# The gated-recurrence mixer of an audio tower layer, written out in three overlapped stages

**Profile.** How to read it: one execution, slowest core, us unless ns; L and a number is a source line. 1 busy time by engine, 2 the same in 40 slices (tenths; PEclk the granted TensorE clock), 3 DMA queues, 4 the chain that set the end, 5 groups by cost and what they waited for, 6 DMA issues and landing times.

```text
span 1493.9 us, 25808 instructions
## 1 busy us (share of the span) xinstructions
PE 1386.6 (93%) x6752; PEld 1031.4 (69%) x6752; DVE 1036.1 (69%) x2303; ACT 994.1 (67%) x2004; POOL 658.2 (44%) x637
## 2 busy tenths in 40 slices
PE   6668999999999999999999999999989999999993
PEld 3334555555555558788888888888868888888873
DVE  2660556766675778777777877878767777777782
ACT  3225767766766655557777777777757777777762
POOL 4231014234314353001446466666666666666662
PEclk8775799999999999999999999999999999999997
DMA  2005667766768721432434345444444444444412
GB/s 53 21 5 198 218 202 248 245 200 229 267 208 285 239 75 50 138 98 64 121 94 124 97 118 151 136 135 135 135 116 135 135 135 135 136 135 141 137 24 52
DMA packets 179625, 207.87 MB, mean 139 GB/s; under 512 B 13041, under 2 KB 143088, under 8 KB 179440
## 3 DMA queue, kind: packets, MB, share of 16 engines
q1 hardware_dynamic: 158640, 191.98, 40.2%
q0 software_dynamic: 20928, 15.22, 6.2%
HBM read 135.55 MB, written 73.13 MB: 140 GB/s over the span
## 4 chain that ended last, share of the span: by engine, by line
PE 77%; DVE 10%; issue 4%; ACT 3%; POOL 2%; DMA 1%; POOLq 0%; DVEq 0%; SPq 0%; ACTq 0%
PE bank L1000 12%; PE bank L1002 11%; PE bank L1001 11%; PE bank L953 7%; PE bank L941 6%; PE bank L1019 5%; PE bank L1020 5%; PE bank L1021 5%; PE bank L925 4%; PE bank L934 2%; DVE same L1553 2%; PE bank L882 2%; POOL rstd L657 1%; PE bank L883 1%; DVE bank L1586 1%
## 5 line engine op out<-in xcount | busy, mean ns | idle before, releaser
L1212 ACT CAST g_hi<-bank 128x512 fp32r<-128x512 f32 (+2 forms) x415 | 240.2, 579 | 231.7 <-DVE bank L1586 227.2
L1542 DVE TENSOR_TENSOR g_lo<-bank,g_hi 128x512 fp32r<-128x512 f32 (+2 forms) x415 | 281.5, 678 | 148.1 <-ACT g_hi L1212 143.7
L1586 DVE TENSOR_TENSOR bank<-act_a,bank 128x512 f32<-128x512 f32 (+2 forms) x415 | 282.4, 680 | 20.2 <-PE bank L1002 8.2
L1237 ACT ACTIVATE act_a<-bank 128x512 f32<-128x512 f32 (+2 forms) x415 | 245.5, 592 | 14.9 <-PE bank L1002 9.5
L758 POOL DMA_INDIRECT token_sums<-y_rows,row_id x124 | 193.1, 1557 | 73.6 <-issue 37.5
L1002 PE MATMUL bank<-x_hi,lo_hnT 128*128 128x512 f32 (+1 forms) x550 | 217.5, 395 | 0.0
L1019 PE MATMUL bank<-g_hi,hi 128*128 128x512 f32 (+3 forms) x495 | 177.0, 358 | 9.1 <-DVE g_lo L1542 9.1
L1020 PE MATMUL bank<-g_lo,hi 128*128 128x512 f32 (+3 forms) x495 | 175.0, 353 | 0.0
L1021 PE MATMUL bank<-g_hi,lo 128*128 128x512 f32 (+3 forms) x495 | 174.3, 352 | 0.0
L1430 DVE CUSTOM_DVE_ANT_0 score<-bank,pos_in 128x374 f32<-128x374 f32 x192 | 104.4, 544 | 100.0 <-PE bank L925 61.6
L698 POOL TENSOR_TENSOR lo<-raw,hi 128x768 fp32r<-128x768 f32 (+2 forms) x120 | 153.6, 1371 | 28.3 <-ACT hi L1154 28.3
(11 more groups left out here) (247 smaller groups left out, 2952.5 us busy)
## 6 DMA issues: line engine op xcount, KB each, us to landing
raw<-in_ffn_w SPq DMA_DIRECT2D x78, 682.5 KB
pos_scores<-pos_out SPq DMA_DIRECT2D x64, 768.0 KB, 3.8
pos_in<-pos_scores SPq DMA_DIRECT2D x192, 187.0 KB, 3.2
raw<-in_ffn_w SPq DMA_DIRECT2D x39, 640.0 KB
xe<-dispatched_x SPq DMA_DIRECT2D x23, 288.0 KB, 2.8
dispatched_x<-pad_rows SPq DMA_DIRECT2D x16, 144.0 KB, 1.9
xe<-dispatched_x SPq DMA_DIRECT2D x16, 144.0 KB, 2.2
token_sums<-y_rows,row_id POOLq DMA_INDIRECT x124, 5.1
```

Source lines behind the costliest of these rows:

```text
L1212: nc.scalar.copy(g_hi[0:rows, buf, 0:w], bank[3 + buf][0:rows, 0:w]).then_inc(g_hi_ready, 1)
L1237: f(act_a[0:rows, buf, 0:w], bank[buf][0:rows, 0:w], ACT.Silu).then_inc(silu_ready, 1)
L1542: v.tensor_tensor(g_lo[0:rows, buf, 0:w], bank[3 + buf][0:rows, 0:w], g_hi[0:rows, buf, 0:w].bitcast(F32), ALU.subtract).then_inc(g_lo_rea ...
L1586: v.tensor_tensor(bank[3 + buf][0:rows, 0:w], act_a[0:rows, buf, 0:w], bank[3 + buf][0:rows, 0:w], ALU.mult).then_inc(product_ready, 1)
```

**Old kernel.**

| what | value |
| --- | --- |
| time, median of 3 | 1499.38 us (1495.34 to 1499.81) |
| the profiled execution's own time | 1495.69 us |
| its span | 1493.9 us |
| PE busy | 1386.6 us (93%) |
| DVE busy | 1036.1 us (69%) |
| ACT busy | 994.1 us (67%) |
| POOL busy | 658.2 us (44%) |
| mean granted TensorE clock | 0.956 of full |

**Reference program.**

```python
def conv(W, b):                       # K = 2 taps
    return x[:, :-1] @ W[:, :, 0].T + x[:, 1:] @ W[:, :, 1].T + b
z, f, o = tanh(conv(W_z, b_z)), sigmoid(conv(W_f, b_f)), sigmoid(conv(W_o, b_o))
c = f * c + (1 - f) * z               # scan over the 374 time steps
h = o * c
# then
x1 = layernorm(h)                     # no weight, no bias, eps = 1e-5
hn = layernorm(x1) * ln_w + ln_b      # input of q, k, v
h  = h + (x1 + attention(hn) @ Wo.T + bo)
h  = h + moe(layernorm(h))            # shared expert and top 4 of 16 experts
```

**Patch.** All loops over the batches of the mixer are written out. x, its transpose, the gates and h get two buffers each (the gates lie in a region that attention uses later), and h's transposes alternate between two PSUM banks. Conv and gates run two batches ahead of the norms, and the scan of `b + 1` stands between the statistics and the normalisations of `b`. The variance is taken once: with v the variance of h, the first norm's scale is (v + eps)^-0.5, and the two norms together are scaled by (v (1 + eps) + eps^2)^-0.5. So `n2` is made from h in one step, and h + x1 is made as h * (rstd + 1) - mean * rstd. The preparation of the attention weights is cut into eight parts, one per turn, which share bank 7.

```diff
 def pool_mixer(b):
-    inverse_root(2 * b)
-    inverse_root(2 * b + 1)
+    pw(var_ready, b + 1)
+    step.did(g.tensor_scalar_add(vareps[:, 0, :], mv[:, :, 1], EPS))
+    step.did(g.tensor_scalar(vareps[:, 1, :], mv[:, :, 1], 1.0 + EPS, EPS * EPS, ALU.mult, ALU.add))
+    step.settle()
+    g.tensor_tensor(rstd[:, :, :], vareps[:, :, :], minus_half[:, :, :], ALU.pow).then_inc(rstd_ready, 1)
+    pw(rstd_ready, b + 1)
+    pw(hx_ready, b)
+    g.tensor_scalar_add(rstd_1[:, :], rstd[:, 0, :], 1.0).then_inc(scales_ready, 1)
+    g.tensor_tensor(mean_rstd[:, :], mv[:, :, 0], rstd[:, 0, :], ALU.mult).then_inc(scales_ready, 1)
     pw(hx_ready, b + 1)
     ... # HX = hx_part + bo_row
 # TensorE
-pe_gates(0)
-pe_attention_setup()
+for b in range(2):
+    pe_x(b)
+    pe_gates(b)
+for b in range(B):
+    pe_h(b)
+    if b + 2 < B:
+        pe_x(b + 2)
+    if b > 0:
+        pe_n2(b - 1)
+    if b + 2 < B:
+        pe_gates(b + 2)
+    pe_attention_setup(b)
 pe.wait_ge(setup_sb, 10)
-with pe.Fori(0, B - 1) as b:
-    pe_h(b)
-    pe_gates(b + 1)
-    pe_n2(b)
-pe_h(B - 1)
 # ScalarE
-act_gates(0)
-act_attention_setup()
-with act.Fori(0, B - 1) as b:
-    act_gates(b + 1)
-    act_hn(b)
+for b in range(2):
+    act_x(b)
+    act_gates(b)
+for b in range(B):
+    if b + 2 < B:
+        act_x(b + 2)
+    if b > 0:
+        act_hn(b - 1)
+    if b + 2 < B:
+        act_gates(b + 2)
+    act_attention_setup(b)
 # VectorE
 def dve_norms(b):
-    dve.wait_ge(h_ps, b + 1)
-    norm_stats(h_rows)
-    normalise(x1, h_rows, 2 * b, None)
-    step.settle()
-    norm_stats(x1_rows)
-    wait(dve, hx_done, b)
-    v.tensor_tensor(hx_part[:, :], bank[4][:, 0:TP], x1[:, :, :].rearrange("p t d -> p (t d)"), ALU.add).then_inc(hx_ready, 1)
     wait(dve, n2_ps, b)
-    normalise(n2, x1_rows, 2 * b + 1, n2_ready)
+    normalise(n2, h_rows(b), 1, b, n2_ready)
+    dve.wait_ge(scales_ready, 2 * b + 2)
+    wait(dve, hx_done, b)
+    for t, src in enumerate(h_rows(b)):
+        ins = v.tensor_scalar(hx_part[:, t * D:(t + 1) * D], src, rstd_1[:, t:t + 1], mean_rstd[:, t:t + 1],
+                              ALU.mult, ALU.subtract)
+    ins.then_inc(hx_ready, 1)
-with dve.Fori(0, B - 1) as b:
-    dve_norms(b)
-    dve_scan(b + 1)
-dve_norms(B - 1)
+for b in range(B):
+    dve.wait_ge(h_ps, b + 1)
+    norm_stats(h_rows(b))
+    if b + 1 < B:
+        dve_scan(b + 1)
+    dve_norms(b)
```

More of the change, by code:

```diff
@@ L234, in build @@
         dump_rows = sb("dump_rows", [P, NT * TOPK])
-        minus_half = sb("minus_half", [P, NT])
+        minus_half = sb("minus_half", [P, 2, NT])
         pad_rows = sb("pad_rows", [P, 4, ROW])
@@ L267, in build @@
         p_stack = sb("p_stack", [P, NPAIR, 512], F32R)
-        x_in = early([P, NT, D])
-        xT = early([P, T_IN + 1])
-        gates = early([P, 3, T])
         fz = early([P, T])
         cell = early([P, T])
-        hT = early([P, TP])
+        hT = [early([P, TP]) for _ in range(2)]
+        x_in = [early([P, NT, D]) for _ in range(2)]
+        xT = [early([P, T_IN + 1]) for _ in range(2)]
         stats = sb("stats", [P, NT, 6])
+        mean_rstd, rstd_1 = sb("mean_rstd", [P, NT]), sb("rstd_1", [P, NT])
         mv = sb("mv", [P, NT, 2])
-        vareps = sb("vareps", [P, NT])
-        rstd = sb("rstd", [P, NT])
-        x1 = sb("x1", [P, NT, D])
+        vareps = sb("vareps", [P, 2, NT])
+        rstd = sb("rstd", [P, 2, NT])
         n2 = sb("n2", [P, NT, D])
@@ L371, in build @@
         yT = over("wT", 0, "yT", [P, 2, PT])
+        gates = [over("pos_in", i * 3 * TP, f"gates{i}", [P, 3, T]) for i in range(2)]
         H2_flat = H2[:, :, :].rearrange("p b d -> p (b d)")
@@ L381, in build @@
         setup_ps, setup_sb = sem("setup_ps"), sem("setup_sb")
-        x_loaded = sem("x_loaded")
         xT_ps, xT_sb = sem("xT_ps"), sem("xT_sb")
+        x_loaded = [sem(f"x_loaded{i}") for i in range(2)]
         conv_ps, conv_sb = sem("conv_ps"), sem("conv_sb")
         hT_ready, h_ps = sem("hT_ready"), sem("h_ps")
-        var_ready, rstd_ready = sem("var_ready"), sem("rstd_ready")
+        var_ready, rstd_ready, scales_ready = sem("var_ready"), sem("rstd_ready"), sem("scales_ready")
         n2_ready, n2_ps, hn_ready = sem("n2_ready"), sem("n2_ps"), sem("hn_ready")
@@ L438, in load_x @@
             def load_x(b):
[L439 to L444, removed]
+                wait(sp, xT_ps, b - 1)
+                sp.dma_start(x_in[b % 2][:, 0:NT - 1, :], a["x"][b, 0:(NT - 1) * P, :].rearrange(
+                    "(t p) d -> p t d", p=P)).then_inc(x_loaded[b % 2], 16)
+                sp.dma_start(x_in[b % 2][0:X_LAST, NT - 1, :], a["x"][b, (NT - 1) * P:T_IN, :]).then_inc(x_loaded[b % 2], 16)
+            for b in range(2):
+                load_x(b)
             for i, n in enumerate(COLUMNS):
@@ L457, in _ @@
             sp.dma_start(sum_dram[NTILES * P:NTILES * P + PT, :].rearrange("(t p) d -> p t d", p=P), pad_rows[:, :, 0:D]).then_inc(zeroed, 16)
-            with sp.Fori(1, B) as b:
+            for b in range(2, B):
                 load_x(b)
@@ L636, in _ @@
             step.did(g.iota(ids_f[:], pattern=[[P, NT]], base=0, channel_multiplier=1, allow_small_or_imprecise_dtypes=True))
-            step.did(g.memset(minus_half[:], -0.5))
+            step.did(g.memset(minus_half[:, :, :], -0.5))
             step.did(g.memset(before[:], 0.0))
-            step.did(g.memset(hT[:, T:TP], 0.0))
+            for i in range(2):
+                step.did(g.memset(hT[i][:, T:TP], 0.0))
             step.did(g.memset(probs[:, :, T:TP], 0.0))
@@ L649, in _ @@
             step.settle()
-            g.memset(vareps[:], 1.0).then_inc(consts_ready, 1)
+            g.memset(vareps[:, :, :], 1.0).then_inc(consts_ready, 1)
             def inverse_root(n):
                 pw(var_ready, n + 1)
-                step.did(g.tensor_scalar_add(vareps[:], mv[:, :, 1], EPS))
+                step.did(g.tensor_scalar_add(vareps[:, 0, :], mv[:, :, 1], EPS))
                 step.settle()
-                g.tensor_tensor(rstd[:], vareps[:], minus_half[:], ALU.pow).then_inc(rstd_ready, 1)
+                g.tensor_tensor(rstd[:, 0, :], vareps[:, 0, :], minus_half[:, 0, :], ALU.pow).then_inc(rstd_ready, 1)
             def pool_mixer(b):
-                inverse_root(2 * b)
-                inverse_root(2 * b + 1)
+                pw(var_ready, b + 1)
+                step.did(g.tensor_scalar_add(vareps[:, 0, :], mv[:, :, 1], EPS))
+                step.did(g.tensor_scalar(vareps[:, 1, :], mv[:, :, 1], 1.0 + EPS, EPS * EPS, ALU.mult, ALU.add))
[5 more added lines that the diff above has]
+                g.tensor_tensor(mean_rstd[:, :], mv[:, :, 0], rstd[:, 0, :], ALU.mult).then_inc(scales_ready, 1)
                 pw(hx_ready, b + 1)
-                g.tensor_tensor(HX[:, bass.ds(b, 1), :].rearrange("p o (t d) -> p (o t) d", d=D),
+                g.tensor_tensor(HX[:, b, :].rearrange("p (t d) -> p t d", d=D),
                                 hx_part[:].rearrange("p (t d) -> p t d", d=D),
@@ L673, in _ @@
             pw(weights_in, 16 * WEIGHTS_IN)
-            split(t_ready, 1, t_k, hi_k, lo_k, 512)
             def copy_hn(b):
@@ L680, in copy_hn @@
                 g.tensor_copy(hnb[:, :], hnT[:, bass.ds(b * TP, TP)]).then_inc(hnb_ready, 1)
-            PER = 2
-            with pool.Fori(0, B - 1) as b:
-                step.enter(b, PER)
+            for b in range(B - 1):
+                if b == 4:
+                    split(t_ready, 1, t_k, hi_k, lo_k, 512)
                 pool_mixer(b)
-            step.leave(B - 1, PER)
             def diag(b, h):
@@ L712, in pool_body @@
                 if prev:
-                    inverse_root(2 * B + b - 1)
+                    inverse_root(B + b - 1)
                 heads = list(range(NH - 3 if att else NH)) if nxt else []
@@ L807, in _ @@
                     ins.then_inc(setup_ps, 1)
[L809 to L818, removed]
-                ins.then_inc(setup_ps, 1)
[L821 to L827, removed]
@@ L829, in pe_gates, with pe_attention_setup @@
-            def pe_gates(b):
-                pe.wait_ge(x_loaded, 32 * b + 32)
+            mi = bank[7]
+            square = [att_raw[:, n, :] for n in range(5)]
+            def pe_attention_setup(part):
+                if part == 0:
+                    pe.wait_ge(weights_in, 16 * WEIGHTS_IN)
+                    pe.wait_ge(consts_ready, 1)
+                if part < 2:
+                    wait(pe, setup_sb, 2 + part)
+                    for n, w in enumerate(square[4 * part:4 * part + 4]):
+                        ins = tr(mi[:, n * P:(n + 1) * P], w, ident[:])
+                elif part == 2:
+                    pe.wait_ge(setup_sb, 4)
+                    for t in range(4):
+                        rows = P if t < 3 else NPOS - 3 * P
+                        ins = tr(mi[:, t * P:t * P + rows], pos_raw[0:rows, t, :], ident[0:rows, 0:rows])
+                elif part == 3:
+                    pe.wait_ge(setup_sb, 5)
```

(99 more changed lines are left out.)

**Estimate beforehand.** TensorE was taken to bound the mixer after the change; 32 us from batch 7 starting earlier and some 2 us from shorter last norms gave 1499.4 - 34 = 1465 us, 8 times in 10 between 1451 and 1480 us.

**Outcome.** Change in run time: -2.4%.

The changed kernel takes 1462.31 us (median of 4, 1461.29 to 1464.48) where the kernel before takes 1499.58 us in the same comparison: a ratio of 0.976, 95% interval 0.9739 to 0.9781, so 37 us less. The profiled execution took 1463.13 us, its span is 1461.1 us, 32.8 us shorter than the span of before.

What follows compares the result with a forecast made beforehand.

Steps and rivals of the forecast that it cites:

- the mixer was one serial chain and lay on the path to the end: Mixer: each batch runs serially from h's transposes to the next scan, 10.87 us a turn, and attention begins only afterwards.
- the preparation would no longer stand ahead of batch 0: Mixer start: without the weight preparation in front, batch 0 should start about 5 us earlier, near 22 us.
- TensorE would set the new turn, at 7.3 us,: Mixer turns: TensorE becomes the bound at 7.3 us a turn, taken between 6.5 us at full and 8.5 us at mixed clock.
- the 6.5 us that I had estimated at full clock: Mixer turn: TensorE's estimated time at full clock, including gaps and a part of the weight preparation.
- VectorE's 6.82 us in ten: Mixer: VectorE's busy time before, from which savings and +0.7 us for the addition gave about 5.3 us after.
- the shorter norms of the last batch would give back 2 us: Mixer end: shorter norms of the last batch save some 2 us more before attention's spread matmuls.
- Six turns of 7.3 us and a last one of 4.5 us: Mixer turns: from a start near 22 us they put batch 7 at about 71 us instead of 103, saving 32 us.
- The way to the other side: Mixer: TensorE stays at clock 0.50, turns take about 12 us, kernel ends at about 1504 us; chance of slower 0.02.

**Why the prediction was right in its sum and wrong about the bound.**

The kernel went from 1499.6 us to 1462.3 us, a ratio of 0.976; forecast were 1465 us and 1451 to 1480 us.

**The main cause.** Attention gets under way only when the mixer's last batches are through, and a turn of the mixer (from h's transposes of one batch to those of the next) fell from 10.87 us to 6.13 us: 33.2 us over seven turns. The first spread matmul (q times `spread_q_hi`), taken as the start of attention, came 35.9 us earlier (113.28 to 77.38 us), of 37 us measured. Two parts of the change do most of this, each worth about the same. In the changed kernel VectorE's scan runs beside GpSimd's power and is off the ring; put back behind the norms, it makes attention start 13.2 us later than with the change (1474.8 us). With the second variance put back, and its second power and normalisation, attention starts 13.1 us later (1473.0 us). One variance alone, in the kernel before, brought 12.6 us (1484.6 us), so it is worth about the same with the rest of the change and without it. The preparation of the attention weights in parts is the third: put back in front of the turns it costs 15.3 us (1474.3 us). These steps are not shares of a sum, for the preparation put back this way is slower than it was before: about 14 us instead of 10.5, from its first transpose to those of batch 0. What the double buffers and the gates two batches ahead give by themselves was not separated.

**That the mixer was one serial chain and lay on the path to the end** was right. The mixer's gain arrived at the end of the kernel: in the two profiles the span is 32.8 us shorter, 3.1 us less than the start of attention moved, and those 3.1 us lie within the spread of the untouched rest (1378.9 to 1384.4 us in five other kernels).

**That the preparation would no longer stand ahead of batch 0** and the start would be 5 us earlier was right in kind; it was 3.7 us (27.07 to 23.34 us), since conv and gates of batch 1 stand there now.

**That TensorE would set the new turn, at 7.3 us,** is the step that failed. I took TensorE's busy time at a mixed clock and compared it only with VectorE's busy time. The clock was 1.00 from 30 to 60 us, and TensorE was busy 26.0 us of these 30, which is 5.5 us in 6.35; the 6.5 us that I had estimated at full clock were 1 us too long. It was not the bound: with the power on GpSimd taken over 3 columns instead of 6 and TensorE's work unchanged, the distance from one batch's power to the next one's fell from 6.35 to 5.88 us and the time to 1456.3 us; with the preparation's matmuls out of the turns it stayed at 6.36 us. What binds is a ring through two engines that are each only partly busy (GpSimd 7.1 and VectorE 7.9 us in ten). A ring is the closed chain of operations that must each end before the same one can come again. Of its 6.35 us, GpSimd's bias row takes 1.00, its two variance operations 0.41 and 0.80 and its power 1.73 us; then VectorE's normalisation takes 1.05 and its h + x1 0.96 us; the remaining 0.4 us are the handovers between them.

**The working also mixed two units:** VectorE's 6.82 us in ten were used as if they were microseconds of a turn. That did little harm by luck. 6.82 was the highest of the stretches; the mean from 30 to 100 us was 6.3 us in ten, which is 6.8 us in a turn of 10.87 us. VectorE came to 5.0 us in 6.35 where 5.3 us were forecast.

**That the shorter norms of the last batch would give back 2 us** held for the norms and not for the end of the mixer. GpSimd's first power (variances to the -0.5) of batch 7 in the kernel before and in the changed one, each from its chain of waits (start us, us, what):

```profile
105.50 0.89 POOL rstd L657
```

```profile
71.74 1.37 POOL rstd L667
```

From there to the first spread matmul it was 7.8 us before and is 5.6 us now. But the power now starts 5.5 us after the transposes of batch 7 instead of 2.3 us, since the transposes have run ahead of the ring: when they start, at 66.28 us, n2 and the bias row of batch 6 are still to come (67.54 and 69.62 us). So the tail from the transposes of batch 7 to the spread matmul is 11.1 us instead of 10.1.

**How the sum came out close** is luck in part. Six turns of 7.3 us and a last one of 4.5 us, a term for which no row stood, are 48.3 us; the seven turns took 42.9. Against these 5.4 us too many stand 1.3 us that the start was later than forecast and 3.0 us by which the tail missed.

**The way to the other side,** TensorE at half clock throughout, did not happen in the mixer. (Its 1504 us are about 3 us more than its batch 7 at 105 us accounts for, and no row stood for them.) In what follows the mixer it did: from 77 to 129 us the clock was 0.50, as from 113 to 164 us before, so this stretch moved with the work and took about as long, 52 and 51 us.

**What to carry to other kernels.**

When several engines are each busy 60 to 90%, do not take the busiest for the bound: write down the ring of one turn (each operation that must end before the next can start, until the same one comes again, each engine's program order included) and add its pieces. A wait that a reordering hides can come back as a longer instruction elsewhere, so price small operations on GpSimd with VectorE's neighbours in view. A software pipeline that lets a stage lag behind another pays that lag at its end.

**What the hardware showed that was not expected.**

GpSimd and VectorE slow each other in both directions, with no semaphore between the instructions concerned. In the ring of the changed kernel GpSimd runs the variance operations at 37.69 us (0.41 us) and 38.18 us (0.80 us) and the power at 39.06 us (1.73 us). VectorE in the same stretch, from the timeline (start us, us):

```profile
37.40 0.61 DVE L1330 SCALAR_TENSOR_TENSOR arena<-gates 128x374 f32<-128x374 f32 x1
38.04 0.94 DVE L1334 TENSOR_TENSOR_SCAN arena<-gates,arena 128x374 f32<-128x374 f32 x1
39.02 0.55 DVE L1337 TENSOR_TENSOR arena<-arena,gates 128x374 f32<-128x374 f32 x1
```

The second variance operation, on 3 columns, lasts until 38.98 us, where the scan ends too (38.04 + 0.94); with VectorE idle it took 0.20 us. The first took 0.41 instead of 0.23 us and the power 1.73 instead of 1.35 us. That is 1.15 us in each turn of 6.35. With the scan put back behind the norms it is the other way round: the bias row on GpSimd starts first (45.17 us), and the scan (45.58 us) takes 1.62 us instead of 0.94. The three VectorE instructions of the fence all read two tensors in SBUF. Two such inputs may not be needed in every case: in the kernel before, the last normalisation reads one tensor (x1) from SBUF, and beside GpSimd's bias row and the splits that follow it took 2.71 us for its three pieces. Beside the bias row alone it took 1.40 us (at 56.52 us). The first normalisation, which reads PSUM, took 1.05 us (at 31.11 us). No row shows the form that reads SBUF with GpSimd idle. The longest case:

```profile
109.76 0.87 POOL L664 TENSOR_TENSOR HX<-arena,bo_row 128x384 f32<-128x384 f32 x1
109.90 2.71 DVE L1283 TENSOR_SCALAR n<-x,mv,rstd 128x128 f32<-128x128 f32 x3 [0.94 <-POOL rstd L657]
```

In the changed kernel the normalisation of the last batch reads PSUM and took 1.05 us beside small GpSimd operations.

The Trainium skill, page "SBUF — State Buffer", section "Who interferes with whom", states that a VectorE instruction with two SBUF inputs contends with a GpSimd instruction that reads SBUF, and that whichever was issued first makes the other wait. The traces agree, with 0.80 against 0.20 us and 1.62 against 0.94 us. No run here separated the port from other causes, as for instance by a scan with one input elsewhere.

The power on GpSimd took 0.875 us over 3 columns and 1.36 us over 6, both with VectorE idle: some 0.16 us for each column more. One power over both norms' columns is therefore cheaper than two, but not free.
